# Weights of three stages loaded one stage earlier, reordered copies in patch attention, layernorm rows in groups of four, and routed rows scattered back by token

## The edit

- PatchWeights, ExpertWeights and GatedWeights are new objects that live across stages: each is loaded by SyncE in the stage ahead of the one that uses it (PatchWeights in the ternary feed-forward). GatedWeights includes the context rows and the four affine columns, whose loads ScalarE issued before.
- In l1a, ScalarE copies the projected queries, keys and values from the side bank ahead of the first exponentials of their round, no longer behind them.
- The layernorm over all rows takes 4 tiles at a time: the statistics of the next four are taken before the normalisations of these four, with one power for each four.
- In l2r each slot row grows from 128 to 132 floats and carries its token's number (slots that stay empty carry numbers beyond the tokens). The outputs of a tile are scattered by that number to token order in HBM, by GpSimd, three tiles behind its weight copies. When all 23 scatters have landed, SyncE loads the rows with four plain DMAs. The 23 plain stores and 16 gathers go away.

```diff
 def dve_layernorm_all(dve, sh, out, stats, moments, stats_done, moments_done, rstd_done, normed):
 
-    for n in range(NT):
-        dve.bn_stats(stats[:, n, :], sh.x_all[:, n, :]).then_inc(stats_done, 1)
-    dve.wait_ge(stats_done, NT)
-    for n in range(NT):
-        dve.bn_aggr(moments[:, n, 0:2], stats[:, n, :]).then_inc(moments_done, 1)
-    dve.wait_ge(moments_done, NT)
-    dve.tensor_scalar(moments[:, :, 2:3], moments[:, :, 1:2], LN_EPS, None, ALU.add).then_inc(moments_done, 1)
-    dve.wait_ge(rstd_done, 1)
-    for n in range(NT):
-        dve.tensor_scalar(out[:, n, :], sh.x_all[:, n, :], moments[:, n, 0:1], moments[:, n, 3:4],
-                          ALU.subtract, ALU.mult).then_inc(normed, 1)
+    def find(g):
+        tiles = range(4 * g, 4 * (g + 1))
+        for n in tiles:
+            dve.bn_stats(stats[:, n, :], sh.x_all[:, n, :]).then_inc(stats_done, 1)
+        dve.wait_ge(stats_done, 4 * (g + 1))
+        for n in tiles:
+            dve.bn_aggr(moments[:, n, 0:2], stats[:, n, :]).then_inc(moments_done, 1)
+        dve.wait_ge(moments_done, 5 * g + 4)
+        dve.tensor_scalar(moments[:, 4 * g:4 * (g + 1), 2:3], moments[:, 4 * g:4 * (g + 1), 1:2], LN_EPS, None,
+                          ALU.add).then_inc(moments_done, 1)
+
+    find(0)
+    for g in range(NT // 4):
+        if g + 1 < NT // 4:
+            find(g + 1)
+        dve.wait_ge(rstd_done, g + 1)
+        for n in range(4 * g, 4 * (g + 1)):
+            dve.tensor_scalar(out[:, n, :], sh.x_all[:, n, :], moments[:, n, 0:1], moments[:, n, 3:4],
+                              ALU.subtract, ALU.mult).then_inc(normed, 1)
 
 
 def pool_rstd_all(pool, sh, moments, moments_done, rstd_done):
 
-    pool.wait_ge(moments_done, NT + 1)
-    pool.tensor_tensor(moments[:, :, 3:4], moments[:, :, 2:3],
-                       sh.half[:, 0:1].unsqueeze(2).to_broadcast([P, NT, 1]), ALU.pow).then_inc(rstd_done, 1)
+    for g in range(NT // 4):
+        pool.wait_ge(moments_done, 5 * (g + 1))
+        pool.tensor_tensor(moments[:, 4 * g:4 * (g + 1), 3:4], moments[:, 4 * g:4 * (g + 1), 2:3],
+                           sh.half[:, 0:1].unsqueeze(2).to_broadcast([P, 4, 1]), ALU.pow).then_inc(rstd_done, 1)
...
-            sp.dma_start(w_gate[:, :, :], sh.dram["L1_ffn_w1"].rearrange("e d f -> d e f")).then_inc(w_loaded, 16)
-            sp.dma_start(w_up[:, :, :], sh.dram["L1_ffn_w3"].rearrange("e d f -> d e f")).then_inc(w_loaded, 16)
-            w2 = sh.dram["L1_ffn_w2"]
-            for c, (at, n) in enumerate(CH):
-                sp.dma_start(w_down[0:n, :, c, :], w2[:, at:at + n, :].rearrange("e f d -> f e d")).then_inc(w_loaded, 16)
+            gw.load(sp, sh)
...
-            pe.wait_ge(w_loaded, 80)
+            pe.wait_ge(ew.loaded, 80)
...
-            sp.dma_start(w1[:, :], sh.dram["L2_xattn_W1"]).then_inc(w_loaded, 16)
-            sp.dma_start(ctx_rows[:, :, :], sh.dram["ctx_1024"].rearrange("b (q p) d -> p (b q) d", p=P)).then_inc(ctx_loaded, 16)
-            sp.dma_start(w2[:, :, :], sh.dram["L2_xattn_W2"].rearrange("(c p) d -> p c d", p=P)).then_inc(w_loaded, 16)
             mq.load(sp, sh)
             rw.load(sp, sh)
...
-            with nc.allow_non_contiguous_dma(reason="affine columns"):
-                for j, n in enumerate(("ln_g", "ln_b", "cln_g", "cln_b")):
-                    act.dma_start(affine[:, j:j + 1], sh.dram["L2_xattn_" + n].rearrange("(d o) -> d o", o=1)).then_inc(affine_loaded, 16)
-            act.wait_ge(affine_loaded, 64)
+            act.wait_ge(gw.small_loaded, 64)
...
-            for j in range(ST):
-                sp.wait_ge(y_done, j + 1)
-                sp.dma_start(rw.slots_out[j * P:(j + 1) * P, :], y[:, j, :]).then_inc(y_stored, 16)
+            sp.wait_ge(y_stored, 16 * ST)
+            for i in range(NT // GROUP):
+                at = slice(GROUP * i, GROUP * (i + 1))
+                sp.dma_start(back_rows[:, at, :], rw.token_rows[GROUP * i * P:GROUP * (i + 1) * P, :]
+                             .rearrange("(t p) d -> p t d", p=P)).then_inc(gathered[i], 16)
...
+            pool.memset(xn[:, :, D:rw.WIDE], 0.0).then_inc(consts, 1)
+            pool.wait_ge(consts, 5)
+            pool.iota(xn[:, :, D], [[P, NT]], base=0, channel_multiplier=1,
+                      allow_small_or_imprecise_dtypes=True).then_inc(consts, 1)
...
+            def scatter_rows(j):
+                pool.wait_ge(token_ready, j // rw.CHUNK + 1)
+                pool.wait_ge(y_done, j + 1)
+                pool.indirect_dma_start(out=rw.token_rows, out_offset=bass.IndirectOffsetOnAxis(ap=token[:, j:j + 1], axis=0),
+                                        in_=y[:, j, :], in_offset=None).then_inc(y_stored, 16)
+
             for j in range(ST):
                 copy_weights(j, pool.value_load(expert_i[0:1, j:j + 1], min_val=0, max_val=E - 1))
+                if j >= 3:
+                    scatter_rows(j - 3)
+            for j in range(ST - 3, ST):
+                scatter_rows(j)
             pool.wait_ge(y_stored, 16 * ST)
-            for n in range(NT):
-                pool.indirect_dma_start(out=back_rows[:, n, :], out_offset=None, in_=rw.slots_out,
-                                        in_offset=bass.IndirectOffsetOnAxis(ap=slot_i[:, n:n + 1], axis=0)).then_inc(gathered[n // GROUP], 16)
...
+                if j % rw.CHUNK == 0:
+                    i = j // rw.CHUNK
+                    a, z = CHUNKS[i]
+                    dve.wait_ge(rows_loaded[i], 16)
+                    dve.tensor_copy(token[:, a:z], rows[:, a:z, D]).then_inc(token_ready, 1)
...
-        sp.wait_ge(self.zeroed, 1)
-        sp.dma_start(self.slots_in.rearrange("(t p) d -> p t d", p=P),
-                     self.zeros[:, :].unsqueeze(1).to_broadcast([P, self.TILES, D])).then_inc(self.blanked, 16)
+        sp.wait_ge(self.zeroed, 3)
+        slots = self.slots_in.rearrange("(t p) d -> p t d", p=P)
+        sp.dma_start(slots[:, :, 0:D], self.zeros[:, :].unsqueeze(1).to_broadcast([P, self.TILES, D])).then_inc(self.blanked, 16)
+        sp.dma_start(slots[:, :, D:self.WIDE], self.blank_ids[:, :, :]).then_inc(self.blanked, 16)
...
-            for j, n in enumerate(("wq", "wk", "wv", "wo")):
-                sp.dma_start(wT[:, j, :], sh.dram["L1_xattn_" + n]).then_inc(w_loaded, 16)
-            with nc.allow_non_contiguous_dma(reason="bias columns"):
-                for j, n in enumerate(("bq", "bk", "bv")):
-                    sp.dma_start(bias_cols[:, j:j + 1], sh.dram["L1_xattn_" + n].rearrange("(d o) -> d o", o=1)).then_inc(w_loaded, 16)
-            sp.dma_start(bias_row[:, :], sh.dram["L1_xattn_bo"].rearrange("(o d) -> o d", o=1)).then_inc(w_loaded, 16)
+            ew.load(sp, sh)
...
                     behind(copy_turned, b, par, r, 1, first, 1)
+                    if r == 1 and more:
+                        copy_queries_keys(b + 1, 1 - par, fills(b, 2))
+                    if r == 2 and more:
+                        copy_values(b + 1, 1 - par, fills(b, 3))
                     exponents(b, par, r, 0)
                     if r % 2:
                         behind(copy_out, b, par, r, 2, first)
                     if r == 0 and more:
                         copy_rows(fills(b, 1))
-                    if r == 1 and more:
-                        copy_queries_keys(b + 1, 1 - par, fills(b, 2))
-                    if r == 2 and more:
-                        copy_values(b + 1, 1 - par, fills(b, 3))
                     behind(copy_turned, b, par, r, 1, first, 2)
                     for s in range(1, SUB - 1):
                         exponents(b, par, r, s)
 
-            act.wait_ge(w_loaded, 16 * 8)
...
+class PatchWeights(Phase):
+
+    def __init__(self, nc, ctx):
+        super().__init__(nc, ctx, "patchw")
+        self.wT = self.sbuf("wT", [P, 4, D])
+        self.bias_cols = self.sbuf("bias_cols", [P, 3])
+        self.bias_row = self.sbuf("bias_row", [1, D])
+        self.loaded = self.sem("loaded")
+
+    def load(self, sp, sh):
+        for j, n in enumerate(("wq", "wk", "wv", "wo")):
+            sp.dma_start(self.wT[:, j, :], sh.dram["L1_xattn_" + n]).then_inc(self.loaded, 16)
+        with self.nc.allow_non_contiguous_dma(reason="bias columns"):
+            for j, n in enumerate(("bq", "bk", "bv")):
+                sp.dma_start(self.bias_cols[:, j:j + 1], sh.dram["L1_xattn_" + n].rearrange("(d o) -> d o", o=1)).then_inc(self.loaded, 16)
+        sp.dma_start(self.bias_row[:, :], sh.dram["L1_xattn_bo"].rearrange("(o d) -> o d", o=1)).then_inc(self.loaded, 16)
+
+
+class ExpertWeights(Phase):
+
+    E, F = 8, 352
+
+    def __init__(self, nc, ctx):
+        super().__init__(nc, ctx, "expertw")
+        self.w_gate = self.sbuf("w_gate", [P, self.E, self.F])
+        self.w_up = self.sbuf("w_up", [P, self.E, self.F])
+        self.w_down = self.sbuf("w_down", [P, self.E, 3, D])
+        self.loaded = self.sem("loaded")
+
+    def load(self, sp, sh):
```

(85 more changed lines are left out.)

73 lines of the change are left out of this document (37 added, 36 removed).

## The program it belongs to

```python
x = x + _L0_xattn_ref(_layernorm(x), ...)
x = x + _L0_ffn_ref(_layernorm(x), ...)
x = x + _L1_xattn_ref(_layernorm(x), ctx_1024, ...)   # 16 heads of 8, masked softmax
x = x + _L1_ffn_ref(_layernorm(x), w1, w3, w2)        # 8 experts by position: (silu(x@w1) * (x@w3)) @ w2
x = x + _L2_xattn_ref(_layernorm(x), ctx_1024, ...)   # attention + silu(gate)*val @ W2
x = x + _L2_ffn_ref(_layernorm(x), ...)
x = x + _L3_xattn_ref(_layernorm(x), ctx_1024, ...)
x = x + _L3_ffn_ref(_layernorm(x), ...)

def _L2_ffn_ref(input_features, centroids, ln_g, ln_b, w1, b1, w2, b2):
    x = input_features.reshape(-1, D)
    eid = jnp.argmax(x @ centroids.T, axis=-1)        # one of 8 experts for each token
    alpha = jax.nn.sigmoid(jnp.sum(x * centroids[eid], axis=-1, keepdims=True))
    xn = (x - mu) * jax.lax.rsqrt(var + EPS)
    xln = xn * ln_g[eid] + ln_b[eid]
    for e in range(E):
        h = jax.nn.relu(xln @ w1[e] + b1[e])
        ffn = ffn + onehot[:, e:e + 1] * (h @ w2[e] + b2[e])
    return x + alpha * ffn
```

## Where the time went without the edit

| | us |
|---|---|
| time, median of 3 runs | 1208.75 (1207.65 to 1209.12) |
| the profiled execution's own time | 1206.73 |
| its span | 1205.0 |
| PE busy | 906.0 (75%) |
| PEld busy | 600.1 (50%) |
| DVE busy | 738.5 (61%) |
| ACT busy | 583.5 (48%) |
| POOL busy | 510.8 (42%) |

### Profiler output for the unedited kernel

How to read it: one execution, slowest core, us unless ns; L and a number is a source line. 1 busy time by engine, 2 the same in 40 slices (tenths; PEclk the granted TensorE clock), 3 DMA queues, 4 the chain that set the end, 5 groups by cost and what they waited for, 6 DMA issues and landing times. The chain is left out here.

```text
span 1205.0 us, 24534 instructions
## 1 busy us (share of the span) xinstructions
PE 906.0 (75%) x8536; PEld 600.1 (50%) x8537; DVE 738.5 (61%) x2422; ACT 583.5 (48%) x1429; POOL 510.8 (42%) x414
## 2 busy tenths in 40 slices
PE   2788824368898985888899999965293488885997
PEld 2333312235665663646466666645293245554564
DVE  1566678348888754763488888856011488884343
ACT  1566617348777762322577777730182144441110
POOL 1000015747666540010255555532535188894211
PEclk8899965569999996989799999985597599997999
DMA  4000000000000005090000000000211000001000
GB/s 107 1 1 1 1 1 1 0 10 2 2 1 0 1 2 144 17 292 9 10 11 20 11 11 11 3 2 1 85 37 45 17 1 1 0 2 51 9 10 18
DMA packets 39340, 28.54 MB, mean 24 GB/s; under 512 B 8497, under 2 KB 35010, under 8 KB 39234
## 3 DMA queue, kind: packets, MB, share of 16 engines
q1 hardware_dynamic: 37634, 25.06, 7.5%
q0 software_dynamic: 1024, 2.10, 0.6%
q10 hardware_dynamic: 576, 0.00, 0.0%
HBM read 22.04 MB, written 5.11 MB: 23 GB/s over the span
## 5 line engine op out<-in xcount | busy, mean ns | idle before, releaser
L2895 POOL TENSOR_TENSOR l2a_probs<-l2a_probs,l2a_inverse 128x1024 f32<-128x1024 f32 x64 | 121.2, 1893 | 104.3 <-DVE l2a_inverse L3030 104.3
L3005 ACT ACTIVATE l2a_probs<-l2a_masked,l2a_minus_max 128x256 f32<-128x256 f32 x256 | 126.8, 497 | 34.4 <-DVE l2a_minus_max L3052 34.1
L2385 POOL TENSOR_TENSOR l1a_probs<-l1a_probs,l1a_minus_max 128x512 f32<-128x512 f32 x96 | 97.6, 1040 | 59.5 <-DVE l1a_minus_max L2674 59.5
L2674 DVE CUSTOM_DVE_ANT_0 l1a_probs<-l1a_scores,l1a_mask 128x256 f32<-128x256 f32 x256 | 91.9, 420 | 14.6 <-PE l1a_scores L2460 10.4
L2952 PE MATMUL l2a_scores_even<-l2a_kT,l2a_qT 64*128 64x256 f32 x256 | 73.8, 410 | 8.1 <-DVE l2a_minus_max L3052 6.9
L3038 DVE STREAM_TRANSPOSE l2a_probsT<-l2a_probs 128x1024 f32<-128x1024 f32 x64 | 77.8, 1215 | 0.9 <-POOL l2a_probs L2895 0.9
L559 ACT ACTIVATE l0a_probs<-l0a_scores 128x1024 f32<-128x1024 f32 x64 | 62.3, 1021 | 32.6 <-PE l0a_scores L470 32.6
L1613 POOL TENSOR_TENSOR l3a_probs<-l3a_probs,l3a_inverse 128x1024 f32<-128x1024 f32 x32 | 75.5, 2361 | 0.1
L2952 PE MATMUL l2a_scores_odd<-l2a_kT,l2a_qT 64*128 64x256 f32 x256 | 73.9, 410 | 0.0
L2934 PE MATMUL l2a_out_sums<-l2a_probsT,l2a_values 32*64 32x256 f32 x2048 | 66.1, 394 | 5.0 <-DVE l2a_probsT L3038 5.0
L3052 DVE CUSTOM_DVE_ANT_0 l2a_masked<-l2a_scores_odd,l2a_mask 128x256 f32<-128x256 f32 x128 | 48.8, 417 | 33.6 <-PE l2a_scores_odd L2952 23.3
(11 more groups left out here) (359 smaller groups left out, 2223.0 us busy)
## 6 DMA issues: line engine op xcount, KB each, us to landing
route_w<-in_L_ffn_w SPq DMA_DIRECT2D x1, 2048.0 KB, 12.9
route_w<-in_L_ffn_w SPq DMA_DIRECT2D x4, 512.0 KB, 8.9
l2a_mask<-in_mask_BxSxS_ff SPq DMA_DIRECT2D x8, 256.0 KB, 2.7
route_slots_in<-route_zeros SPq DMA_DIRECT2D x1, 1472.0 KB, 7.8
route_slots_out<-l2r_y SPq DMA_DIRECT2D x23, 64.0 KB, 1.5
l1f_w_gate<-in_L_ffn_w SPq DMA_DIRECT2D x1, 1408.0 KB, 6.5
l1f_w_up<-in_L_ffn_w SPq DMA_DIRECT2D x1, 1408.0 KB, 10.8
l2r_rows<-route_slots_in SPq DMA_DIRECT2D x5, 256.0 KB, 4.3
```

Source lines behind the costliest of these rows:

```text
L2385: pool.tensor_tensor(rows, rows, minus_max[:, r % 2, 2 * s:2 * s + 2].unsqueeze(2).to_broadcast([P, 2, S]), ALU.subtract).then_inc(lowered, 1)
L2674: last = dve.tensor_tensor_reduce(out=probs[:, r % 2, j, i, :], in0=scores[:, j, i, :], in1=mask[:, par, q, :], scale=-1.0, scalar=LARGEST ...
L2895: pool.tensor_tensor(buf, buf, inverse[:, u % 4, :].unsqueeze(2).to_broadcast([P, G, S]), ALU.mult).then_inc(scaled, 1)
L3005: last = act.activation(probs[:, u % 4, j, :], masked[:, u % 2, j, :], ACT.Exp, scale=-1.0, bias=minus_max[:, u % 2, j:j + 1], accum_out=s ...
```

## On the chip

Faster: a run takes 2.5% less time than it did.

| | before | after |
|---|---|---|
| time, median, us | 1208.2 (1200.36 to 1209.12, 4 runs) | 1174.7 (1173.01 to 1179.47, 4 runs) |
| profiled execution: time, span | 1206.73, 1205.0 | 1179.47, 1177.6 |
| mean granted TensorE clock | 0.873 | 0.883 |

The ratio is 0.9749, with a 95% interval of 0.9722 to 0.9775: about 30 us less. The two traces differ by 27.4 us. The execution traced after the change was the slowest of its four and had the lowest clock of them (0.883; the runs near 1173 us had 0.894), which fits that the two traces show less than the ratio does.

The account below looks back on a forecast made before the run. The prediction took the change to act at stage boundaries, where no engine is near full and one wait ends last. Savings of 6 + 4 + 2 + 2 + 2 + 4 + 9 less 5 gave 24 us, so 1185 us, range 1174 to 1200.

Parts of the forecast that it names:

- the end of the routed stage: Routed stage's tail: last scatters and four plain loads, about 12 us, replace gathers and waits of 23; 9 us less.
- The charge of 5 us: Routed stage: GpSimd's scatter and copy, 1.85 us per tile, nearly use up its idle time; 5 us charged for falling behind.
- The 2.02 us: Routed stage: TensorE's time per tile, taken as 46.54 / 23, set against 1.85 us of GpSimd work.
- Loads a stage ahead: Stage starts: early weights save 6 us in the gated stage, 2 in patch attention, 4 in the experts with rows by fours.
- the wait of 11.8 us for the affine columns: Gated stage start: ScalarE's wait holds up TensorE; loaded earlier, it falls back to the layernorm, 6 us sooner.
- The layernorm by fours: Grouping rows by fours gives some 2 us in each of the routed stage and the last attention.
- The copies ahead of the exponentials: Patch attention: copying values ahead of the exponentials returns part of TensorE's wait but delays the exponentials; 4 us counted.
- The sum of 25.1 us of waiting: Patch attention: TensorE and its loads wait 13.9 + 11.2 us for the copy of the values.
- The bad case: GpSimd bounds routed tiles (15 us more), tail saves nothing, delayed exponentials cost 15 us: 1213 us; slower given 0.04.

## Afterwards

### Why the prediction was right, and where its terms were off

The forecast was 1185 us, 24 us less, in a range of 1174 to 1200; the time is 1174.7 us, at the lower end of the range, the ratio 0.9749 (about 30 us less). The direction and the kind of the causes were right. The main cause is that GpSimd's serial indirect transfers no longer stand behind the last product of the routed stage: 13.8 of the 27.4 us between the two traces. Nearly every size was off, and the errors partly cancel: 24 us were forecast, and the terms as the traces show them, below, come to 28.5 us.

- **Main cause, the end of the routed stage.** The forecast was 9 us saved (its own estimate of 12 us in place of 23 would have given 11). The stretch from the last add into y to the last add into x went from 24.2 to 10.4 us. With the stores and gathers put back alone it was 24.3 us, and the kernel took 1189.3 us. That is 13.9 us, half of the 27.4 us between the two traces. Before, 16 indirect transfers of about 1.24 us each stood in series on GpSimd after the last store had landed. After, only two scatters stand behind the last product, then one round of plain loads. With all 23 scatters moved behind the weight copies the stretch was 32.1 us and the kernel took 1200.7 us: it is the overlap with the multiplies that pays, not the scatter as such.
- **The charge of 5 us for GpSimd was not paid.** The forecast set 1.85 us of GpSimd's work for a tile beside a TensorE step of 2.02 us and still charged 5 us, a term with no sum behind it. The 2.02 us is also not the step: it is 46.54 us of busy time in a stretch that is longer than the multiplies, by 23, where the adds into y came every 1.85 us on average (40.7 / 22) and every 1.90 us in the middle of the stage. There GpSimd's records fill the step: 0.98 us of scatter, 0.62 of copy and 0.29 between, 1.89 in all. The stretch of the multiplies stayed at 40.7 us all the same, and TensorE waited for no weights in it. It is nearly full: with one more copy of 0.61 us for each tile the step was 2.32 us and the stretch 48.1 us.
- **Loads a stage ahead.** Forecast 2 us in patch attention, 4 in the experts (with the grouping) and 6 in the gated stage, 12 in all; the traces show 1.3, 5.8 and 3.9, 11.0 in all. With the loads alone put back into their own stages the three starts were 9.8 us longer and the kernel took 1186.9 us. In the gated stage the wait of 11.8 us for the affine columns was worth 4 us, because the first rows are turned only about 5 us into the stage: its statistics start at 501.6 us and the first copy with the affine columns at 506.7, where these were at 509.0 and 517.9 before. What then holds up that copy is TensorE's turning of the normalised rows, which the forecast put 2 us too early.
- **The layernorm by fours.** Forecast 2 us in the routed stage and 2 in the last attention. In the routed stage it gave 1.2 us: the last tile is normalised 10.2 to 10.3 us after the first statistics in the six traces with groups of four (the changed kernel and five variants of it), and 11.5 us in the two with all 16 at once. The lengths of the stage hide that, as the work from there to the slot numbers took 17.6 to 18.1 us in five traces, at a granted clock of 0.59 or 0.60, the kernel before among them, and 19.5 us in three at 0.50 (the lower of the clock's two levels, 1.2 GHz), the changed kernel among them. The last attention gained nothing (19.7 us to its first scores before, 19.8 after): the last normalisation comes 11.8 us into the stage, 11.7 before. Its first small power started 2.25 us after its moments were ready, behind a memset that GpSimd begins 2.8 us into the stage; that this ate the gain is read from the traces, and no run moved the memset. In the experts, with all 16 tiles at once the first product comes 2.4 us later. Loads (4.5) and grouping (2.4) taken back alone add to more than the 5.8 us that both save: in the kernel before, the first gate product waited 3.8 us for the weights after its rows were ready, so there earlier rows alone would have gained nothing.
- **The copies ahead of the exponentials.** Forecast 4 us in the body of patch attention. The sum of 25.1 us of waiting on which it rests counts the same waits twice, once for the matmuls (13.9) and once for their weight loads (11.2), as both wait for the copy of the values at the same time. The matmuls' wait for the values fell from 13.9 to 3.0 us, and the scores' wait for VectorE rose from 6.0 to 12.2 us: TensorE only reached the next wait sooner with most of what it gained. Over the body, TensorE was not busy for 25.8 us before and 23.0 after. With the copies put behind again alone it was 25.5 us, and 22.9 to 23.4 us in all six traces with the copies ahead, so the order is worth about 2.5 us. The body itself went only from 196.9 to 196.3 us, as the products took 173.3 us at a granted clock of 0.96 in place of 171.1 at 0.97; with the copies behind again it was 201.2 us at 0.94. The times, 1176.8 and 1174.7 us, are not told apart.
- **The bad case.** The forecast's way to end slower names 1213 us. Its conditions, routed tiles that take 15 us more, nothing from the end of the stage and 15 us lost in patch attention, with the other savings of 16 us kept, add up to 1223 us. None of them came.
- **What was not in the forecast.** 2.9 us at the start of the multi-query attention: PE's busy time for the same products was 8.05 us at a granted clock of 0.64 in the one trace before, and 5.2 us at 1.00 in the trace after. It was 5.2 us at 1.00 too with each of the four parts of the change taken back alone, the early loads among them, so none of them alone brings the low clock back; whether the kernel before always has it is open. The runs of one kernel spread by 3 to 12 us, and those at a higher clock are mostly the shorter ones (1173.0 us at a mean clock of 0.894, 1179.5 us at 0.883); that the traces differ by 27.4 us where the ratio gives about 30 is within it.

The Trainium skill's page "DMA: Bandwidth & Descriptors", section "Anatomy of one DMA", puts a fixed cost of some 2.0 us on a DMA issued by GpSimd, most of it the wait for the write's receipt. The trace agrees for the 64 KB scatters, 2.2 us from issue to landing. Here that time is paid once, behind the last scatter; what stood in series 16 times before was GpSimd's issue, 1.24 us each. The same page, "Issuing engine by pattern", names GpSimd as the engine for indirect transfers, as it is in every trace here.

### What to carry to other kernels

Indirect transfers that GpSimd issues one after another belong under the multiplies, not behind them: write the rows to their final places as each tile is done, and fetch them with a few plain loads. Before you add work to an engine, put its sum for one tile (here 1.89 us) beside the measured step (1.90 us), not beside a busy time divided by the tiles: equal still cost nothing here, and 0.61 us more made the step 0.42 us longer. A wait that goes away counts only for what the next wait does not take: look at what that consumer waits for next, and do not add an engine's matmul and weight-load rows for one event. When the idle time and the length of a stage disagree between traces, look at the granted clock before the order of the work. And when a step is split so that its first part is ready earlier, see what stands ahead of that part in the other engine's program.

### What the runs showed of the hardware

- An indirect DMA of 128 rows of 512 bytes holds GpSimd for 0.95 to 0.98 us, and 0.30 us pass until the next one, in either direction (scatter or gather); 23 of them took 28.8 us in series. With one copy of 0.62 us between two scatters the gap ahead of the next was 0.29 us, with two copies 0.17 us.
- A power on GpSimd took 1.03 us for 128x4 elements and 2.91 to 2.95 us for 128x16: four small ones cost 4.1 us, so splitting it into four is dearer by 1.2 us.
- The granted clock of TensorE differs between executions of the same work: 0.64 once and 1.00 in seven traces over the same products, 0.94 and 0.97 over the same order of patch attention. The same 70 or so products of the routed stage kept PE busy for 13.7 to 14.0 us at 0.59 or 0.60 and for 15.4 us at 0.50. Effects under 5 us were read stage by stage, beside the clock, and not from one total.
